# Position constants made among the first tiles, dense weights loaded later, keys spread by mask columns, last tiles centred by ScalarE

**Profile.** How to read it: one execution, slowest core, us unless ns; L and a number is a source line. 1 busy time by engine, 2 the same in 40 slices (tenths; PEclk the granted TensorE clock), 3 DMA queues, 4 the chain that set the end, 5 groups by cost and what they waited for, 6 DMA issues and landing times. The chain is left out here.

```text
span 760.7 us, 14554 instructions
## 1 busy us (share of the span) xinstructions
PE 640.1 (84%) x4576; PEld 464.7 (61%) x4576; DVE 418.5 (55%) x1098; ACT 259.4 (34%) x644; POOL 184.6 (24%) x218
## 2 busy tenths in 40 slices
PE   6699998949988999999948316586799999999991
PEld 6589997948864555555524214473377777777771
DVE  0156665147847666565568898687544444444440
ACT  0123333414541111111237785541133434344440
POOL 3012121042223000000004450000334454455422
PEclk9799999558989999999965555555799999999997
DMA  9833221245002000000032153897112322332223
GB/s 290 153 94 96 88 82 22 47 119 75 8 1 33 1 1 0 1 0 1 0 90 67 21 51 56 201 276 233 51 27 49 51 43 47 51 48 42 49 22 99
DMA packets 94520, 51.09 MB, mean 67 GB/s; under 512 B 68117, under 2 KB 86710, under 8 KB 94422
## 3 DMA queue, kind: packets, MB, share of 16 engines
q1 hardware_dynamic: 81058, 36.47, 20.4%
q0 software_dynamic: 10048, 11.51, 8.7%
q10 hardware_dynamic: 3348, 2.28, 1.3%
HBM read 35.52 MB, written 13.31 MB: 64 GB/s over the span
## 5 line engine op out<-in xcount | busy, mean ns | idle before, releaser
L1871 POOL DMA_INDIRECT sums_of<-xn,token_i x39 | 61.8, 1584 | 99.9 <-ACT xn L1849 94.4
L1780 PE MATMUL bank<-weights,big 128*128 x468 | 82.7, 327 | 1.4 <-ACT big L1840 1.4
L1026 DVE SCALAR_TENSOR_TENSOR h<-bank,comb,h 128x192 f32<-128x192 f32 x144 | 50.4, 411 | 56.1 <-PE bank L940 56.1
L1780 PEld LDWEIGHTS bank<-weights,big 128*128 128x128 f32 x468 | 75.1, 190 | 2.2 <-issue 2.2
L927 PE MATMUL bank<-xnT,weights 128*128 128x512 f32 x144 | 69.8, 608 | 0.5 <-PEq L490 0.5
L968 ACT ACTIVATE qks<-bank 128x512 f32<-128x512 f32 x36 | 21.5, 597 | 131.3 <-PE bank L931 127.6
L940 PEld LDWEIGHTS bank<-weights,qks 128*128 128x128 f32 x288 | 47.0, 194 | 28.9 <-issue 19.0
L940 PE MATMUL bank<-weights,qks 128*128 128x192 f32 x288 | 57.7, 345 | 2.6 <-DVE h L1026 2.6
L1755 PE MATMUL bank<-qks,big 128*128 x156 | 57.0, 488 | 0.7 <-ACT big L1826 0.6
L1864 POOL DMA_INDIRECT xnT<-x_rows,token_i x39 | 38.2, 980 | 74.4 <-DVE token_i L1630 62.8
L1840 ACT ACTIVATE big<-bank,b1c 128x128 f32<-128x128 f32 x117 | 34.4, 365 | 46.7 <-PE bank L1769 46.7
(11 more groups left out here) (290 smaller groups left out, 1190.4 us busy)
## 6 DMA issues: line engine op xcount, KB each, us to landing
xload<-in_x SPq DMA_DIRECT2D x16, 384.0 KB, 3.2
weights<-in_L_ffn_W SPq DMA_DIRECT2D x8, 576.0 KB, 7.2
big<-in_L_tok_proj_weight SPq DMA_DIRECT2D x4, 576.0 KB, 8.1
weights<-vbd SPq DMA_DIRECT2D x4, 576.0 KB, 8.0
qks<-in_L_ffn_W SPq DMA_DIRECT2D x4, 576.0 KB, 5.3
qks<-in_L_ffn_W SPq DMA_DIRECT2D x12, 192.0 KB, 5.8
v_scratch<-vt POOLq DMA_DIRECT2D x32, 48.0 KB, 2.1
pos_scratch<-big SPq DMA_DIRECT2D x8, 192.0 KB, 1.9
```

What stands on the lines that cost most here:

```text
L1026: nc.vector.scalar_tensor_tensor(tile, bank[6 + k // 2][:, (k % 2) * E:(k % 2 + 1) * E], comb[:, ds(blk * TPB + k, 1), e:e + 1].rearrange( ...
L1780: mm = nc.tensor.matmul(bank[6 + u][:, 0:E], hiddenT[:, u, c * P:(c + 1) * P], w2_all[:, ds(expert, 1), c, :].rearrange("p a n -> p (a n)" ...
L1871: pool.indirect_dma_start(out=sums_of, out_offset=bass.IndirectOffsetOnAxis(ap=token_i[:, t:t + 1], axis=0), in_=xn[:, t % 2, :], in_offse ...
```

**Starting point.**

| what | value |
|---|---|
| median of three runs | 761.43 us |
| profiled execution, its own time | 762.38 us |
| its span in the trace | 760.7 us |
| TensorE busy | 640.1 us (84%) |
| VectorE busy | 418.5 us (55%) |
| ScalarE busy | 259.4 us (34%) |
| GpSimd busy | 184.6 us (24%) |
| mean granted TensorE clock | 0.848 |
| DMA traffic in the first two fortieths of the span | 290 and 153 GB/s |

**Reference program.**

```python
h = token_embedding(x) + proj_bias                # 128 images x 16 tokens, 192 wide
# first attention: relative positions enter through two small tables
pos_k = rel_table @ Wpk + bpk ; pos_q = rel_table @ Wpq + bpq
scores = q.k + q.pos_k + pos_q.k
h = h + softmax(scores / sqrt(3 D)) @ v @ Wo + bo
h = h + dense_mixture(layernorm(h))               # 8 experts and a shared one
# second attention: 8-bit fake quantisation, one scale per tensor
xq = fake_quant(layernorm(h))                     # needs max |x| over all tokens
h = h + attention(xq @ fake_quant(w_qkv) + b_qkv) # q, k, v, probabilities quantised too
h = h + sparse_mixture(layernorm(h))              # 8 experts, top 2
```

**Modification.**

- The position constants leave the first block. Their matmuls follow step 1 of the tile loop on TensorE (bank 7 in place of 6), the copies follow step 3 on ScalarE, the products step 5 on VectorE.
- The loads of `SPLIT` (output weights, gate and dense weights) are issued after the loads of tiles 2 and 3, not after those of tiles 0 and 1.
- In the second attention the keys are spread by six products with a column of `hmask` in place of two with a broadcast mask.
- For the last four dense tiles ScalarE makes mean minus `h`; VectorE keeps the moments and the largest magnitude. The sign is turned back in the scale.

```diff
-def steps(eng, n, stages):
+def steps(eng, n, stages, at=None, between=None):
...
     for s in range(head):
         fixed(s)
+        if s == at:
+            between()
...
                 for t in range(2):
                     load_x(sp, t, t)
-                for dest, src in SPLIT:
-                    sp.dma_start(dest, src).then_inc(late_consts, 16)
...
                 for t in range(2, 4):
                     load(t, t % 2)
+                for dest, src in SPLIT:
+                    sp.dma_start(dest, src).then_inc(late_consts, 16)
...
-                steps(pe, NT, [(score, 4), (project, 2), (embed, 0), (transpose, 1)])
+                def positions():
+                    for n, (w, rel) in enumerate(((wpk, relr), (wpk, relr), (wpq, relf), (wpq, relf))):
+                        g = n % 2
+                        for c in range(2):
+                            mm = nc.tensor.matmul(bank[7][0:EH, 32 * n:32 * n + REL], w[:, c, g * EH:(g + 1) * EH],
+                                                  rel[:, c, :], start=(c == 0), stop=(c == 1))
+                        mm.then_inc(pos_ps, 1)
+
+                pe.wait_ge(consts, LOADED)
+                steps(pe, NT, [(score, 4), (project, 2), (embed, 0), (transpose, 1)], 1, positions)
...
-                steps(act, NT, [(copy_s, 4), (copy_qk, 2), (copy_x, 1), (deviation, 0)])
+                steps(act, NT, [(copy_s, 4), (copy_qk, 2), (copy_x, 1), (deviation, 0)], 3, positions)
...
-                steps(dve, NT, [(keys, 3), (values, 2), (norm, 1), (residual, 0)])
+                dve.wait_ge(consts, LOADED)
+                steps(dve, NT, [(keys, 3), (values, 2), (norm, 1), (residual, 0)], 5, positions)
...
+                nc.scalar.activation(sdev[:, 0:1], eps[:, 0:1], ACT.Sqrt)
+                for t in range(LAST, NT):
+                    act.wait_ge(ln3, 2 * t + 2)
+                    nc.scalar.activation(xall[:, t, :], h[:, t, :], ACT.Identity, bias=meanvars[:, t, 0:1], scale=-1.0)\
+                        .then_inc(centred, 1)
...
-                for t in range((NB - 1) * TPB, NT):
-                    dve.wait_ge(y_done, 4 * (EXP * NB - 1) + t - (NB - 1) * TPB + 1)
-                    centre(t)
+                for t in range(LAST, NT + 1):
+                    if t < NT:
+                        dve.wait_ge(y_done, 4 * (EXP * NB - 1) + t - LAST + 1)
+                        moments_at(t)
+                    if t > LAST:
+                        range_at(t - 1)
...
-                    shape = [EH, 2 * IPT, HG, S]
-                    for g in range(2):
-                        nc.vector.tensor_tensor(
-                            kbd16[:, n % 2, g, :, :].rearrange("p b (m j) -> p b m j", m=HG),
-                            k16[:, n % 2, g, :].rearrange("p (b j) -> p b j", j=S).unsqueeze(2).broadcast_to(shape),
-                            kmask16[:, :, :].unsqueeze(1).broadcast_to(shape), ALU.mult).then_inc(k_ready[n % 2], 1)
+                    images = k16[:, n % 2, :, :].rearrange("p g (b j) -> p (g b) j", j=S)
+                    for m in range(HG):
+                        to = kbd16[:, n % 2, :, :, m * S:(m + 1) * S].rearrange("p g b j -> p (g b) j")
+                        nc.vector.tensor_scalar(to, images, hmask[:, m:m + 1], None, ALU.mult)\
+                            .then_inc(k_ready[n % 2], 1)
```

More of the change, by code:

```diff
@@ L409, in _ @@
                     act.dma_start(buf[:, :], a[name].partition_broadcast(P)).then_inc(late_consts, 16)
[L411 to L417, removed]
             @block.tensor
@@ L430, in _ @@
                             mm.then_inc(wtok_ps, 1)
[L432 to L438, removed]
             @block.vector
@@ L444, in _ @@
                     nc.vector.tensor_copy(wtok[:, k, :], bank[k][:, 0:E]).then_inc(wtok_done, 1)
-                for n in range(4):
-                    dve.wait_ge(pos_sb, n + 1)
-                    dest = (pkbd, pqbd)[n // 2]
-                    nc.vector.tensor_tensor(
-                        dest[:, n % 2, :, :],
-                        pos[:, n // 2, n % 2, :].unsqueeze(1).broadcast_to([EH, HG, REL]),
-                        hmask[:, :].unsqueeze(2).broadcast_to([EH, HG, REL]), ALU.mult).then_inc(pos_bd, 1)
         embedded, h_done, ln1, sdev1, inv1, xn1, tr1, xt1 = (early_sem(n) for n in (
@@ L488, in v_slot @@
             return v_slots[n % RING].rearrange("p (b k) -> p b k", k=EH)
+        LOADED = 16 * len(LOADS + ROWS + BIASED + BIASED)
         with nc.Block() as block:
@@ L587, in copy_s, with positions @@
                                          ACT.Copy).then_inc(s_sb, 1)
-                steps(act, NT, [(copy_s, 4), (copy_qk, 2), (copy_x, 1), (deviation, 0)])
+                def positions():
+                    act.wait_ge(consts, LOADED)
+                    act.wait_ge(pos_ps, 4)
+                    for n in range(4):
+                        nc.scalar.activation(pos[:, n // 2, n % 2, :], bank[7][0:EH, 32 * n:32 * n + REL],
+                                             ACT.Identity, bias=colb[:, 2 + n // 2, n % 2:n % 2 + 1]).then_inc(pos_sb, 1)
+                    nc.scalar.activation(ident16[:, :], ident[:, :], ACT.Copy).then_inc(pos_sb, 1)
+                    nc.scalar.activation(hmask16[:, :], hmask[:, :], ACT.Copy).then_inc(pos_sb, 1)
+                steps(act, NT, [(copy_s, 4), (copy_qk, 2), (copy_x, 1), (deviation, 0)], 3, positions)
                 act.wait_ge(late_consts, 16 * len(LATE + LATE_ROWS + SPLIT))
@@ L619, in keys, with positions @@
                             ALU.mult).then_inc(kbd_done, 1)
-                steps(dve, NT, [(keys, 3), (values, 2), (norm, 1), (residual, 0)])
+                def positions():
+                    for n in range(4):
+                        dve.wait_ge(pos_sb, n + 1)
+                        dest = (pkbd, pqbd)[n // 2]
+                        nc.vector.tensor_tensor(
+                            dest[:, n % 2, :, :],
+                            pos[:, n // 2, n % 2, :].unsqueeze(1).broadcast_to([EH, HG, REL]),
+                            hmask[:, :].unsqueeze(2).broadcast_to([EH, HG, REL]), ALU.mult).then_inc(pos_bd, 1)
+                dve.wait_ge(consts, LOADED)
+                steps(dve, NT, [(keys, 3), (values, 2), (norm, 1), (residual, 0)], 5, positions)
             @block.sync
@@ L669, in _ @@
                 pe.wait_ge(qk_sb, NT)
+                pe.wait_ge(pos_bd, 4)
                 for j in range(S):
@@ L871, in tower @@
         EXP = NE0 + 1
+        LAST = (NB - 1) * TPB
         wq1_loaded, b1_loaded, amw, prw, ln3 = (sem(n) for n in ("wq1_loaded", "b1_loaded", "amw", "prw", "ln3"))
@@ L1029, in add, with moments_at @@
                             ALU.mult, ALU.add).then_inc(y_done, 1)
-                def centre(t):
+                def moments_at(t):
                     nc.vector.bn_stats(all_moments[:, t, :], h[:, t, :]).then_inc(ln3, 1)
@@ L1035, in centre, with range_at @@
                     nc.vector.bn_aggr(meanvars[:, t, :], all_moments[:, t, :]).then_inc(ln3, 1)
-                    dve.wait_ge(ln3, 2 * t + 2)
-                    nc.vector.tensor_scalar(xall[:, t, :], h[:, t, :], meanvars[:, t, 0:1], None, ALU.subtract)\
-                        .then_inc(centred, 1)
+                def range_at(t):
                     dve.wait_ge(centred, t + 1)
                     absmax(stats[:, X_, t:t + 1], xall[:, t, :]).then_inc(ranged, 1)
+                def centre(t):
+                    moments_at(t)
+                    dve.wait_ge(ln3, 2 * t + 2)
+                    nc.vector.tensor_scalar(xall[:, t, :], h[:, t, :], meanvars[:, t, 0:1], -1.0, ALU.subtract, ALU.mult)\
+                        .then_inc(centred, 1)
+                    range_at(t)
                 def weight_scales():
@@ L1092, in _ @@
                 scales(dve, pr3, sc3, X_, X_ + 1)
-                nc.vector.tensor_scalar(sdevs[:, 0, :], sdevs[:, 1, :], qi[:, X_:X_ + 1], None, ALU.mult).then_inc(sc3, 1)
+                nc.vector.tensor_scalar(sdevs[:, 0, :], sdevs[:, 1, :], qi[:, X_:X_ + 1], -1.0, ALU.mult, ALU.mult)\
+                    .then_inc(sc3, 1)
                 nc.vector.tensor_scalar(prod[:, 0:1], qs[:, X_:X_ + 1], qs[:, WQ_:WQ_ + 1], None, ALU.mult)\
@@ L1353, in _ @@
                     pe.wait_ge(q5, n + 1)
-                    pe.wait_ge(k_ready[n % 2], 2 * (n // 2 + 1))
+                    pe.wait_ge(k_ready[n % 2], HG * (n // 2 + 1))
                     wait(pe, low5, n - 1)
@@ L1372, in keys @@
                     act.wait_ge(kr5, n + 1)
-                    wait(act, k_ready[n % 2], 2 * (n // 2))
+                    wait(act, k_ready[n % 2], HG * (n // 2))
                     nc.scalar.activation(k16[:, n % 2, :, :], flat_k[n % 2], ACT.Identity,
```

**After the run.** The kernel now needs 1.5% less time.

| what | before | after |
|---|---|---|
| median | 762.09 us (4 runs, 761.07 to 763.29) | 750.56 us (4 runs, 748.48 to 751.25) |
| ratio, 95% interval | | 0.985 (0.9831 to 0.9869) |
| profiled execution, its own time | 762.38 us | 748.48 us |
| its span | 760.7 us | 746.8 us |
| TensorE busy | 640.1 us | 634.8 us |

The change is worth 11.5 us. The profiled execution of after happens to be its fastest run, 2.1 us under the median, so spans of this trace must not be subtracted without asking where those 2.1 us are. In the session of the four experiments the kernel before took 761.45 us (median of eleven fast runs, 759.32 to 763.55; a twelfth, slow one of 2066.47 us is left out), and the ratios given there are to those runs.

What follows compares the result with a forecast made beforehand. Three places one after another on the path were to add their savings: start 7.5, score stage (bounded by ScalarE) 2.4, dense end 0.9 us. 761.4 - 7.5 - 2.4 - 0.9 = 750.6 us, range 745.5 to 757.0 us.

Steps and rivals of the forecast that it cites:

- constants early, embedding at about 26.2 us, 8.9 us gained: Start: with dense weights moved later, constants arrive before 25 us and embedding starts at about 26.2 instead of 35.11 us.
- the clock, 1.4 us for the first two tiles: Start, TensorE: without the idle time that lowered the clock, the first two tiles' 24 matmuls gain about 1.4 of 5.81 us.
- 2.8 us of small matmuls and 0.5 us on other engines come back, 0.5 us hidden: Tile loop: sixteen small matmuls return 2.8 us, perhaps 0.5 in a wait; copies and products elsewhere return about 0.5 us.
- the dense weights arrive before tile 4 is wanted: Start: dense weights, about 2 MB, loaded behind tiles 2 and 3 should arrive before tile 4 is wanted.
- six key products in 0.2 to 0.25 us each, ScalarE then the limit, 2.4 us kept: Second attention's score stage: spreading falls from 1.81 to 1.2 to 1.5 us a pair; ScalarE bounds, 2.4 us over eight pairs.
- 0.9 us at the dense end: Dense end: four last tiles lose 0.32 us of VectorE each, against one longer hand-over to ScalarE, 0.9 us saved.
- The strongest way to the other side: Key spreading: narrow products run one element a cycle, about 0.6 us each, 14 us more in all, 767 us.

Runs made afterwards that it cites:

- the four experiments: The changed kernel with one thing altered each: dense weights early 754.73 us; position constants in first block 756.37; key products halved 747.39; last tiles centred by VectorE 751.66.

**Why the total came out as forecast, and which steps missed.**

**The main cause** is that the first embedding begins right behind the token weights and at full clock. It began at 35.1 us before and at 26.9 us after, and by the projection of the first tile the lead was 9.15 us (41.87 against 32.72 us), of 11.5 us in all (762.09 to 750.56 us, ratio 0.985, 0.9831 to 0.9869). It has two halves, the dense weights loaded later and the position constants made among the tiles. Undoing the first costs 4.2 us of the median, undoing the second 5.8 us:

| dense weights loaded | position constants made | first embedding | first position matmul of the attention | median |
|---|---|---|---|---|
| early | first block (before) | 35.1 us | 129.7 us | 762.09 us |
| late | first block | 29.0 us | 126.0 us | 756.37 us |
| early | among the tiles | 29.2 us | 124.2 us | 754.73 us |
| late | among the tiles (after) | 26.9 us | 120.5 us | 750.56 us |

The last three rows hold the other parts of the change, the first doesn't. The starts are those of one execution each; that of the second row took 758.36 us, 2.0 us above its median. Either half alone brings the first embedding forward by 6 us and leaves TensorE a pause of 3.3 us just before it; only both remove the pause. Loaded early, the 2 MB of dense weights share the 16 DMA engines with the small constants (mean busy share 1.20 from 16 to 25 us, 0.59 with late loads), and the last constant arrives at 29.2 us whether position constants or embeddings wait for it. They do not share a queue, as the prediction had it: SyncE issues the weights and ScalarE the constants. Made in the first block, the position constants keep every engine from embedding until the last product is done: 4.6 us from the end of the token weights (24.4 us) to the first embedding (29.0 us), even with the constants present. The leads at the attention's first matmul are 3.7 us, 5.5 us and, with both, 9.2 us; the 3.7 us are what is left after a wait of 1.62 us for a tile, of which more below.

**Step: constants early, embedding at about 26.2 us, 8.9 us gained.** Right in kind, 0.7 us too much in this trace: 8.2 us. The token weights themselves ended at 26.0 us and not at 25.0, as their matmuls started 0.32 us apart until 13.3 us and not until 11.2, before they went on at 0.16 us. The moment of that change of pace differed from execution to execution, 10.3 to 13.3 us in six traces, so this miss is the execution's. In four traces with late loads they ended between 24.4 and 26.0 us; the three of these that embed at once did so 0.86 or 0.87 us later, at 25.6, 26.2 and 26.9 us.

**Step: the clock, 1.4 us for the first two tiles.** 5.81 to 4.14 us, so 1.7 us. I had scaled the 17.84 us of the 96 matmuls before, which began with 4 us at the slow pace. The granted clock between 25 and 35 us, a stretch with pauses of 4.2 and 3.2 us, was 0.66 before, and is 1.00 now. With the dense weights loaded early alone TensorE paused for 3.3 us and the same matmuls took 5.85 us; with the position constants in the first block alone it was 6.61 us. The clock also fell behind the pause and not only in it: with the weights early it read 1.00 from 29.2 to 30.0 us, 0.50 from 31 to 33 us while the matmuls ran, and 1.00 again from 34 us. The Trainium skill, page "TensorE: Matmul & The Clock Gate", section "Part 1: The HAM clock gate (the "warmup" mystery)", says that idling lowers the array's clock from 2.4 to 1.2 GHz and that work restores it with a delay; the traces agree, with 5.81 to 6.61 us behind a pause and 4.14 us without one.

**Step: 2.8 us of small matmuls and 0.5 us on other engines come back, 0.5 us hidden.** This term of the sum was mis-sized, 2.8 us net against 0.7 us. I took 2.8 us from rows at a granted clock of 0.50; at 1.00 the sixteen matmuls start at 31.41 us and the next work at 32.72 us, 1.3 us, and about half of it lies in the wait for the transposed tile: from the first transpose to the first projection 1.56 us pass, where 0.89 us did (40.98 to 41.87 before). The copies and products on ScalarE and VectorE cost nothing that the later landmarks show: the lead is 9.15 us before them and 9.2 us at 120 us. Among the tiles the copies, at 43.84 us, need no table load in front of them; in the first block they did (32.04 us, 1.28 us).

**Step: the dense weights arrive before tile 4 is wanted.** What counts is tile 4 itself, which is loaded behind them. In the full change its load was issued at 38.5 us and landed 7.3 us later, about 0.2 us before its turn at 46.03 us. In the variant with the position constants in the first block it was issued at 43.3 us and came 1.62 us late. So the step held with hardly any room.

**Step: six key products in 0.2 to 0.25 us each, ScalarE then the limit, 2.4 us kept.** This step failed. One adds 0.26 us from start to start, six take 1.70 us up to the last end against 1.81, the pair goes from 3.97 to 3.85 us, and VectorE stays the limit. The stage shrank from 34.3 us (426.34 to 460.61) to 33.7 us (412.78 to 446.47), 0.6 us and not 2.4. I scaled a product's time with its bytes and left its own cost out. With each product cut to half of its elements six took 1.26 us and one added 0.196 us: 0.13 us of a full product is for its 512 elements and about 0.13 us is not. What that part consists of was not tried. The pair was then 3.43 us, near the 0.80 + 0.72 + 0.80 + 0.72 + 0.60 = 3.64 us that ScalarE's five instructions of a pair last, which overlap a little, and ScalarE was busy for 22.51 of 23 us; so the limit was where I put it, but the change doesn't reach it. The Trainium skill, page "VectorE: DVE Perf Modes", section "The TRN2 errata — SBUF-src ops pay a fixed extra latency per instruction", gives `58 + FD/Accel` cycles at 0.96 GHz, and its section "The perf-mode tier table (the rule you actually need)" four times the plain rate for `tensor_scalar` on bf16 in SBUF. An estimate by that page for 512 elements is (58 + 128) / 0.96 = 194 ns. The slope agrees, 0.26 ns an element here and by the page; the fixed part of that row doesn't: about 129 ns here against 60, and the measurement decides. The errata section of that page of the Trainium skill adds that the row is too low for a single instruction and puts the fixed term at about 150 cycles, an estimate of 156 ns, which is nearer.

**Step: 0.9 us at the dense end.** 1.5 us (4.91 to 3.44 us; with VectorE centring again, 4.91 us). Under-sized, as I counted only the 0.32 us of the centring of each tile. A tile's step went from 1.23 us (375.91 - 374.68 with VectorE centring) to 0.72 us (374.64 - 373.92), 0.51 us. The centring held 0.35 us up to the next start, and it started 0.22 us behind the moments that it needs, where the magnitude of another tile now starts 0.10 us behind them. The last tile gives some back: its magnitude waits 0.28 us for ScalarE's 0.45 us.

**The strongest way to the other side**, narrow products at one element a cycle, 767 us, didn't happen: a product was feared at 0.6 us and adds 0.26 us.

So 9.2 + 0.6 + 1.5 = 11.3 us stand against a measured 11.5, where 7.5 + 2.4 + 0.9 = 10.8 us were forecast from 761.4 us. The closeness of 11.3 to 11.5 says little, as single executions differ by 1 us at the start and by 2 us in the first attention. That the total was met is partly luck: the start and the dense end gave 2.3 us more than their terms and the keys 1.8 us less.

**What to carry to other kernels.**

Where a block must end before the next may start, look at what its last chain is and whether anything in the next block wants it soon; here 1.5 us of matmuls, a table load, four copies and four products put 4.6 us between the token weights and embedding even with their inputs present, where 0.9 us remain without them, and cost 0.7 us in the middle of embedding. Look as well at what shares the DMA engines with the last small constant that the first real work waits for, and move large loads that are needed late behind it, but not in front of the next tile's load with too little time. Splitting one wide product into several narrow, faster ones pays only by what the narrow ones save beyond their own fixed cost.

**What the runs showed of the hardware that was not expected.**

- A VectorE product by a column, 96 partitions and two-byte operands, takes 343 ns for 512 elements and 276 ns for 256 (medians of 48), and a run of six takes 1.70 and 1.26 us. From start to start it is 262 and 196 ns: 0.26 ns an element, and about 0.13 us a product that doesn't depend on its elements.
- The same sixteen small matmuls took 2.8 us at a granted clock of 0.50 (29.20 to 31.97 us before) and 1.5 us at 1.00 (31.41 to 32.88 us).
- The first attention's last stage, unchanged in code, took 54.6 us in one execution at a granted clock of 0.91, and 56.4 to 57.5 us in the five others traced, 0.86 in the four read for it: one execution's clock moved the total by 2 us, more than two of the three parts of this change.
- The first matmuls of the kernel, 128x192 in f32, start 0.32 us apart until 10.3 to 13.3 us after the span's start, depending on the execution, and 0.16 us apart from then on; it moved the end of the 96 by 1.6 us over six traces.
